# Vision tower with attention, experts, memory and pattern layers: batched rank search, split expert weights, early loads and new instruction orders

### Which function is being tuned?

```python
h = tok(x)                                        # patches @ W, class token, positions
h = h + attn(layernorm(h), ...)                   # causal linear attention, 8 heads, two-layer MLP
h = h + ffn(layernorm(h), ...)                    # 8 experts, top 2 of the router, quick gelu
h = h + memory(layernorm(h), ...)                 # 4-tap convolution, normed queries, decaying two-layer memory
h = h + patterns(layernorm(h), ...)
...
def patterns(x):                                  # per token
    input_acts = _gelu(x @ input_patterns.T)                     # 512
    input_repr = keep_only_top(input_acts, 64)
    process_acts = _gelu(input_repr @ process_input_weights.T)   # 256
    top_p_acts, top_p_idx = top_k(process_acts, 128)
    agg_value = softmax(top_p_acts) @ process_values[top_p_idx]
    output_acts = _gelu(agg_value @ output_input_weights.T)      # 512
    return keep_only_top(output_acts, 64) @ output_patterns
```

### Which lines change?

Five things are changed.

Experts: the small arrays are loaded first, then the up weights in eight pieces with a semaphore each, with the down weights behind the first piece. TensorE waits for the split of one expert's weights instead of all eight, ScalarE splits them after the first chunk's `x_hi`. Behind them the same queue loads the weights of the memory and the pattern stage, into tiles that are now claimed before the experts (`mem_in`, `pat_in` replace the semaphores of the two stages, and their own loads are gone).

```diff
+    def claim(self, mem):
+        self.x, self.decay, self.shift = self.sb("x", [P, TOK]), self.sb("decay", [P, L]), self.sb("shift", [P, L])
+        shapes = {"in": (P, NIN), "proc": (P, NIN // P * NPROC), "val": (P, NPROC // P * DPV), "ow": (DPV, NOUT),
+                  "out": (P, NOUT // P * D)}
+        self.pat_w = {n: self.sb(f"pat_w_{n}", list(shape)) for n, shape in shapes.items()}
+        self.taps, self.mem_w = self.sb("conv_taps", [P, TAPS + 1], mem), self.sb("mem_w", [P, 7 * P], mem)
+        self.mem_in, self.pat_in = self.sem("mem_weights_in"), self.sem("pat_weights_in")
...
+                for dst, src in ((router, dram["moe_router"]), (router_b, dram["moe_router_b"].to_broadcast([P, E])),
                                  (down_b, dram["moe_down_b"]), (up_b, dram["moe_up_b"])):
-                    sp.dma_start(dst[:, :], src).then_inc(s_w, 16)
+                    sp.dma_start(dst[:, :], src).then_inc(s_small, 16)
+                for e in range(E):
+                    piece = slice(e * PIECE, (e + 1) * PIECE)
+                    sp.dma_start(w_up[:, piece], dram["moe_up"][:, piece]).then_inc(s_up[e], 16)
+                    if e == 0:
+                        sp.dma_start(w_down[:, :], dram["moe_down"]).then_inc(s_down, 16)
+                sp.dma_start(core.taps[:, :], dram["mem_conv"]).then_inc(core.mem_in, 16)
+                sp.dma_start(core.mem_w[:, :], dram["mem_w"]).then_inc(core.mem_in, 16)
+                for name, tile in core.pat_w.items():
+                    sp.dma_start(tile[:, :], dram[f"pat_{name}"]).then_inc(core.pat_in, 16)
...
+                    pe.wait_ge(s["w_lo"], e + 1)
...
+                    if e == 0:
+                        pe.wait_ge(s_down, 16)
...
-                        pe.wait_ge(s["w_lo"], E)
...
-                        if not b:
-                            for e in range(E):
-                                piece = slice(e * PIECE, (e + 1) * PIECE)
-                                nc.scalar.copy(w_hi[:, piece], w_up[:, piece]).then_inc(s["w_hi"], 1)
                         act.wait_ge(s["xn"], j + 1)
                         at_least(act, s["up"], 16 * (j - 1))
                         nc.scalar.copy(x_hi[par][:, :], xn[par][:, :]).then_inc(s["x_hi"], 1)
+                        if not b:
+                            act.wait_ge(s_small, 16 * 4)
+                            for e in range(E):
+                                piece = slice(e * PIECE, (e + 1) * PIECE)
+                                act.wait_ge(s_up[e], 16)
+                                nc.scalar.copy(w_hi[:, piece], w_up[:, piece]).then_inc(s["w_hi"], 1)
```

```diff
-                    if b:
-                        pe.wait_ge(s["mask"], 6 * m + 3)
-                        scores(1)
                     if e:
                         if a:
                             pe.wait_ge(s["lnd"], 2 * n + 1)
                         else:
                             at_least(pe, s["rz"], c)
-                        mlp1(3, range(0, 4))
+                        mlp1(3, range(0, 2))
+                    if b:
+                        pe.wait_ge(s["mask"], 6 * m + 3)
+                        scores(1)
+                    if e:
+                        mlp1(3, range(2, 4))
...
-                    if there(b):
-                        act.wait_ge(s["ssq"], b + 1)
-                        at_least(act, s["rstd"], b)
-                        f(heads(lnv[:, :], 2), halves(SUMS), ACT.Ln, bias=core.eps).then_inc(s["lnv"], 1)
                     if there(e):
                         act.wait_ge(s["bounded"], e + 1)
                         at_least(act, s["rnorm"], e)
...
                         at_least(act, s["qn"], e)
                         f(rnorm[:, :], lnq[:, :], ACT.Exp, scale=-0.5, bias=core.ln1024).then_inc(s["rnorm"], 1)
                     if there(b):
+                        act.wait_ge(s["ssq"], b + 1)
+                        at_least(act, s["rstd"], b)
+                        f(heads(lnv[:, :], 2), halves(SUMS), ACT.Ln, bias=core.eps).then_inc(s["lnv"], 1)
...
-                    if there(c):
-                        pe.wait_ge(s["stored"], c + 1)
-                        at_least(pe, s["xn"], c - 1)
-                        project(core, CH[par], core.center, half_of(hT, c)).then_inc(s["ch"], 1)
                     if there(d):
                         pe.wait_ge(s["sq"], d + 1)
                         if there(j):
...
                         else:
                             pe.wait_ge(s["lnv"], d)
                         project(core, FIRST, core.mean, half_of(square[1 - par])).then_inc(s["ssq"], 1)
+                    if there(c):
+                        pe.wait_ge(s["stored"], c + 1)
+                        at_least(pe, s["xn"], c - 1)
+                        project(core, CH[par], core.center, half_of(hT, c)).then_inc(s["ch"], 1)
...
-                    if there(c):
-                        act.wait_ge(s["ch"], c + 1)
-                        at_least(act, s["ssq"], c - 1)
-                        f(heads(square[par][:, :], 2), halves(CH[par]), ACT.Square).then_inc(s["sq"], 1)
                     if there(d):
                         nc.scalar.preload_act_table_set("natural_log_exp_and_others")
                         act.wait_ge(s["ssq"], d + 1)
...
                         act.wait_ge(s["lnv"], d + 1)
                         at_least(act, s["xn"], d)
                         f(rstd[:, :], lnv[:, :], ACT.Exp, scale=-0.5).then_inc(s["rstd"], 1)
+                    if there(c):
+                        act.wait_ge(s["ch"], c + 1)
+                        at_least(act, s["ssq"], c - 1)
+                        f(heads(square[par][:, :], 2), halves(CH[par]), ACT.Square).then_inc(s["sq"], 1)
```

```diff
+                class Pick:
+                    def __init__(self, parts, steps_, cand, ladder, togo_, base, ranked, found):
+                        self.parts, self.steps, self.togo, self.base, self.ranked, self.found = parts, steps_, togo_, base, ranked, found
+                        self.rungs, self.cand = heads(ladder[:, :], NT), heads(cand[:, :], NT)
+                        self.here = heads(here[:, 0:NT * steps_], NT)
+                        self.both = both_[:, 0:2 * NT * steps_].rearrange("p (t n s) -> p t n s", t=NT, n=2)
+                    def equal(self):
+                        chain.after(self.ranked)
+                        self.equalled = chain.mark(tt(self.here, over(core.iota48[:, 0:self.steps], NT),
+                                                      self.togo[:, :].unsqueeze(2).to_broadcast([P, NT, self.steps]),
+                                                      ALU.is_equal))
+                    def products(self):
+                        chain.after(max(self.found[-1], self.equalled))
+                        tt(self.both[:, :, 0], self.here, self.rungs[:, :, 0:self.steps], ALU.mult)
+                        self.multiplied = chain.mark(tt(self.both[:, :, 1], self.here, self.rungs[:, :, 1:self.steps + 1],
+                                                        ALU.mult))
+                    def star(self):
+                        chain.after(self.multiplied)
+                        self.starred = chain.mark(v.tensor_reduce(self.cand[:, :, 8 * self.parts + 6:8 * self.parts + 8],
+                                                                  self.both, AX.X, ALU.add))
+                    def check(self):
+                        chain.after(self.starred)
+                        eighths = self.cand.rearrange("p t (q e) -> p t q e", e=8)[:, :, :, 7]
+                        star = self.cand[:, :, 8 * self.parts + 6].unsqueeze(2).to_broadcast([P, NT, self.parts + 1])
+                        return chain.mark(tt(checks[:, self.base:self.base + NT, 0:self.parts + 1], eighths, star, ALU.is_ge))
+                    def alone(self):
+                        self.equal()
+                        self.products()
+                        self.star()
+                        return self.check()
...
-                    chain.after(ranked)
-                    for t in range(NT):
-                        chain.after(found[t])
-                        v.scalar_tensor_tensor(out=stage_proc[t][:, 0:PROC_STEPS], in0=core.iota48[:, 0:PROC_STEPS],
-                                               scalar=togo[:, t:t + 1], in1=rung(t, 0, PROC_STEPS),
-                                               op0=ALU.is_equal, op1=ALU.mult, accum_out=star_proc[:, t:t + 1])
-                        starred.append(chain.mark(v.scalar_tensor_tensor(
-                            out=stage_proc[t][:, PROC_STEPS:], in0=core.iota48[:, 0:PROC_STEPS], scalar=togo[:, t:t + 1],
-                            in1=rung(t, 1, PROC_STEPS + 1), op0=ALU.is_equal, op1=ALU.mult,
-                            accum_out=cand_proc[t][:, 8 * COMBS + 7:8 * COMBS + 8])))
-                    for t in range(NT):
-                        chain.after(starred[t])
```

(102 more changed lines are left out.)

62 lines of the change are left out of this document (20 added, 42 removed).

### What did one profiled run look like?

The page is one execution under the profiler, slowest core; times in us unless marked ns, Lnnn a source line. Parts: engine busy times, 40 slices in busy tenths (PEclk is TensorE's granted clock), DMA queues, the critical chain, the costliest instruction groups (busy, mean ns, idle before and its releaser), DMA issues. The chain is left out here.

```text
span 3203.8 us, 54120 instructions
## 1 busy us (share of the span) xinstructions
PE 2750.4 (86%) x15668; PEld 2338.3 (73%) x15668; DVE 2234.1 (70%) x7895; ACT 1856.5 (58%) x3970; POOL 700.4 (22%) x936
## 2 busy tenths in 40 slices
PE   8799999999999997999999999868766766767666
PEld 6488888888888886999999999646544554545455
DVE  4366766766667663666666666573649999999996
ACT  1255555555565553444444444455558888888885
POOL 0034434434434342000000000005002222222221
PEclk9899999999999998999999999999977878888876
DMA  8323223232232231000000000000000000000000
GB/s 320 125 70 77 61 73 74 60 77 70 64 76 66 69 77 43 1 1 0 0 0 0 0 0 0 6 0 0 0 16 1 6 6 8 6 8 5 8 6 13
DMA packets 99367, 119.60 MB, mean 37 GB/s; under 512 B 18409, under 2 KB 93425, under 8 KB 98866
## 3 DMA queue, kind: packets, MB, share of 16 engines
q1 hardware_dynamic: 98818, 117.36, 13.3%
q10 hardware_dynamic: 432, 0.99, 0.1%
HBM read 38.06 MB, written 4.72 MB: 13 GB/s over the span
## 5 line engine op out<-in xcount | busy, mean ns | idle before, releaser
L1013 ACT ACTIVATE moe_gel<-banks,moe_up_b 128x384 f32<-128x384 f32 x384 | 220.8, 581 | 365.6 <-PE banks L932 365.3
L1069 DVE SCALAR_TENSOR_TENSOR moe_hid<-banks,moe_up_b,moe_gel 128x384 f32<-128x384 f32 x384 | 235.0, 617 | 211.2 <-ACT moe_gel L1013 211.2
L550 PE MATMUL banks<-att_u_hi,att_m_lo 128*128 128x288 f32 x1024 | 327.7, 320 | 2.0 <-DVE att_z L815 2.0
L551 PE MATMUL banks<-att_u_hi,att_m_hi 128*128 128x288 f32 x1024 | 301.8, 295 | 0.0
L552 PE MATMUL banks<-att_u_lo,att_m_hi 128*128 128x288 f32 x1024 | 301.4, 294 | 0.0
L940 PE MATMUL banks<-moe_w_down,moe_hid 128*128 128x128 f32 x2304 | 290.2, 276 | 1.2
L940 PEld LDWEIGHTS banks<-moe_w_down,moe_hid 128*128 128x128 f32 x2304 | 282.4, 191 | 5.7 <-issue 5.0
L930 PE MATMUL banks<-moe_x_hi,moe_w_lo 128*128 128x384 f32 x768 | 281.2, 366 | 4.0 <-POOL moe_x_lo L913 2.8
L932 PE MATMUL banks<-moe_x_hi,moe_w_hi 128*128 128x384 f32 x768 | 258.6, 337 | 0.0
L931 PE MATMUL banks<-moe_x_lo,moe_w_hi 128*128 128x384 f32 x768 | 258.3, 336 | 0.0
L499 POOL TENSOR_TENSOR att_zs<-att_z 128x576 f32<-128x576 f32 x128 | 201.4, 1595 | 184.8 <-ACT att_z L713 127.7
(11 more groups left out here) (347 smaller groups left out, 7542.4 us busy)
## 6 DMA issues: line engine op xcount, KB each, us to landing
x<-in_x SPq DMA_DIRECT2D x32, 858.0 KB, 4.6
att_kk<-att_k_hi SPq DMA_DIRECT2D x256, 72.0 KB, 2.1
att_kk<-att_k_lo SPq DMA_DIRECT2D x256, 72.0 KB, 2.1
att_qq<-att_q_hi SPq DMA_DIRECT2D x256, 72.0 KB, 2.1
att_qq<-att_q_lo SPq DMA_DIRECT2D x256, 72.0 KB, 2.1
out_tokens<-pat_final SPq DMA_DIRECT2D x24, 192.0 KB, 2.1
fold_w<-in_att_w SPq DMA_DIRECT2D x1, 2048.0 KB, 17.8
moe_w_up<-in_moe_up SPq DMA_DIRECT2D x1, 2048.0 KB
```

The costliest lines, as they stand in the source:

```text
L550: mm(out, w["m_lo"][:, m], u_hi[:, of_head(h)], start=h == 0, stop=False)
L551: mm(out, w["m_hi"][:, m], u_hi[:, of_head(h)], start=False, stop=False)
L1013: f(gel[c][:, :], bank[2 * c][:, 0:CHUNK], ACT.Gelu_apprx_sigmoid, bias=up_b[:, 4 * e + c:4 * e + c + 1]).then_inc(s["gelu"], 1)
L1069: v.scalar_tensor_tensor(out=hid[e % 2][:, c * CHUNK:(c + 1) * CHUNK], in0=bank[2 * c + 1][:, 0:CHUNK], scalar=up_b1[:, m:m + 1], in1=gel[ ...
```

### What were the times without the change?

| | before |
|---|---|
| median of 3 runs | 3203.3 us |
| the profiled execution | 3205.7 us, span 3203.8 us |
| mean granted TensorE clock, share of full speed | 0.929 |
| TensorE busy | 2750.4 us (86%) |
| VectorE busy | 2234.1 us (70%) |
| ScalarE busy | 1856.5 us (58%) |
| GpSimd busy | 700.4 us (22%) |

### What did the forecast say?

The prediction took VectorE to bound the pattern stage until ScalarE's load binds, and TensorE to be nearly full in attention. Its terms 45 + 9 + 10 + 12 + 12 + 4 = 92 us gave 3112 us, 8 in 10 between 3082 and 3155 us.

### Did it help?

The kernel now needs 2.8% less time.

The changed kernel takes 3112.74 us (median of 4 runs, 3109.72 to 3115.27) against 3201.89 us before (median of 4). The ratio is 0.9718, with a 95% interval of 0.97 to 0.9736: faster by 2.8%. The forecast was 3112 us. The total is met to the microsecond, its parts are not.

The account below looks back on a forecast made before the run.

Parts of the forecast that it names:

- forecast 45 us: Pattern stage: the batched rank search saves about 1.9 us of VectorE a window, 45 us over 24 windows.
- The first half: Pattern stage: VectorE, busy 636.32 of 640 us, is the limit, and batching saves about 1.9 us a window.
- ScalarE's 12% of slack: Pattern stage: ScalarE, loaded to 88% of the present window, should just follow the faster VectorE.
- the ways to end slower: Strongest: rank operations delay flags and window release, ScalarE's chain limits, new orders open equal waits; slower had chance 0.02.
- ScalarE's chain of 31 us a window: Pattern stage, part of the slower case: this chain turns out to be the real limit of a window.
- the price that it gave, 3215 us: Whole kernel: the time of the slower case, about 3215 us; chance of slower 0.02.
- forecast 12 + 12 + 4 us: New orders: filled waits save 12 us in attention, 12 us in the recall and 4 us in the convolution.
- forecast 9 + 10 us: Early loads: 9 us from TensorE's expert-load wait, 10 us from pattern weights and the start of the memory together.
- the 10 us: Loads: TensorE's 8.1 us wait for pattern weights goes, and a similar, smaller wait at the start of the memory.
- The sum as written: Whole kernel: 45 + 9 + 10 + 12 + 12 + 4 = 92 us saved, so 3112 us.

### Why the total was right and its parts were not

The main cause of the gain, from 3201.89 to 3112.74 us, is the new order of a few instructions in three stages, which TensorE, ScalarE and VectorE had spent waiting in a ring: with the three orders put back alone, and all else of the change kept, the kernel took 3181.73 us, so they are worth 69.0 us. With the rank search put back alone it took 3112.51 us: the largest edit is worth nothing that the kernel's time shows. What is left, some 20 us, is put down to the loads; no run has them alone.

**The pattern stage: forecast 45 us, measured 0.** The forecast said that VectorE, busy 99% of the time, bounds a window (one turn of the pattern stage's loop), that batching the rank search takes 1.9 us from it, and that ScalarE, at 88%, would follow. The first half held: VectorE's busy time per middle window, without the stall told below, fell from 31.5 us (477.40 of 480 us, in windows of 31.7 us) to 29.5 us (459.24 of 480 us in windows of 32.4 us, less 1.5 us), that is 2.0 us. The step that failed is ScalarE's 12% of slack. In a middle window before the change ScalarE was busy 28.0 us and idle 3.8 us, but this idle time was not free: nearly all of it was waiting for TensorE inside a ring (row maximum, exponentials, copy of the transposed weights, aggregation on TensorE, copies, process products on TensorE, activation, threshold rounds, next window). Before the change ScalarE waited for VectorE at the window's start in only 3 of 15 windows, for 1.2 us in all; that line of the waits would have told that two limits stood on top of each other (waits of ScalarE in 480 us before the change: total us, times, longest):

```profile
ACT pat_act_proc L1949 <- PE banks L1849: 32.7, 16, 2.3
ACT pat_aggT L2015 <- PE banks L1901: 12.0, 14, 1.9
...
ACT pat_neg_best L1998 <- DVE pat_best L2251: 1.2, 3, 0.5
```

The faster VectorE then did harm. It released TensorE 7 us ahead of ScalarE, so that TensorE's idle time moved from before the transposes to right before the aggregation, in the ring. After 4.8 us of idling the granted clock was 0.50 (1.2 GHz), and the aggregation and the products behind it took 2.7 us longer (2.82 and 3.35 instead of 1.52 and 1.99 us): windows of 32.4 us. With the idle time filled by matmuls of no use in the 16 windows of the loop, the kernel took 3092.54 us, 20 us less, at windows of about 30.9 us. That is the measured price of the cold stretch, up to the point where VectorE binds again. The Trainium skill, TensorE: Matmul & The Clock Gate, section "HAM oscillation — how this bites in real kernels", has the rule: a wait between bursts lets the clock fall, and each burst starts cold; this trace agrees. A wait that held TensorE back until ScalarE was there kept the aggregation warm and changed nothing (3113.57 us), as it put cold transposes into the ring.

The forecast had named the mechanism among the ways to end slower: ScalarE's chain of 31 us a window as the real limit. No row has the 31 us; ScalarE's windows measured 31.7 us before and 32.4 us after. That part came true, and with it the 45 us went; the price that it gave, 3215 us, needed new waits in the other stages too, which did not come.

**A second loss inside VectorE.** With the timing shifted, GpSimd's addition of the ramp (2.0 to 2.3 us) fell on VectorE's masking operations instead of its searches for maxima. One such operation per window took 2.03 instead of 0.48 us: all 19 additions between 2400 and 3000 us met a stretched operation, 17 of them this one, and in the kernel with the old search 1 of 19 did. The page counts it as busy. With the addition split into three, on top of the matmuls of no use, the excess shrank from 1.6 to 0.7 us a window, though the time did not measurably change (3091.61 against 3092.54 us). The Trainium skill, SBUF — State Buffer, section "SBUF: two separate sides", says that an operation of VectorE with two inputs in SBUF and one of GpSimd that reads SBUF lock each other out for a whole instruction. The trace agrees: the operations held up after the change have two tensor inputs, and the searches with one input were not held up. Two inputs are not the whole condition, though: in the kernel with the old search a TENSOR_SCALAR on three columns, with one tensor input, took 0.70 instead of 0.15 us and ended with GpSimd's addition.

**The orders: forecast 12 + 12 + 4 us (attention, recall, convolution), measured 69.0 us.** By the traces with and without the new orders it is 18.8, 32.6 and 18.1 us. The mechanism was right: a wait taken from the fullest engine of a stage is time gained. The sizes were not. In attention the whole wait for the masked scores (19.8 us) went, where 12 us were taken; TensorE was busy for the same 1173 us. In the recall the wait for the logarithm alone was 22.9 us, where 12 us were taken. TensorE's idle time fell by 26.4 us, and its busy time by 6.2 us with the same matmuls, as the granted clock rose from 0.93 to 0.97. A step, the distance between two logarithms, fell from 8.0 us (every fourth 9.7 us, with a stretch at a granted clock of 0.50) to 6.0 us. The convolution was taken at 4 us. There VectorE is the fullest engine, and its wait of 1.4 us a step for the norm went: its idle time fell from 20.1 to 3.1 us, that is 17 of the 18 us. A step fell from 6.7 to 5.2 us.

All these waits lay in rings. In the recall TensorE's sum of squares stood behind the centring, ScalarE's logarithm behind the square of the next block, and TensorE's next step behind the logarithm. In the convolution ScalarE waited 1.4 us a step for the variance, VectorE 1.4 us for the norm behind it, and TensorE 1.2 us for VectorE. These three are one delay seen from three engines and do not add up: cut at one place, all three went, and the step fell by 1.5 us. So the term that failed is the size of the orders: little over half of the waits in attention and recall, too little for a wait in the convolution that had no row, and nothing for the clock in the recall.

**The loads: forecast 9 + 10 us, about 21 us by the trace.** From attention's last matmul to the first gelu of the experts 28.0 us became 18.6, the start of the convolution fell from 18.0 to 10.8 us, and the first pattern matmul came 0.9 instead of 5.4 us after the stage's first VectorE instruction. With the orders put back alone, the kernel was 18.9 us faster than the kernel before that was measured beside it, and what differs between these two is the loads and the rank search. So this term held as a sum. Inside the 10 us the order was wrong: TensorE's wait of 8.1 us for the pattern weights went, but the stage began only 4.5 us earlier, while the start of the memory, forecast as the smaller one, gave 7.2 us.

So 45 us too much for the patterns and 41 us too little for the orders cancelled out. The forecast total was right by luck. (The sum as written, 92 us taken from 3203.3 us, gives 3111.3 us and not 3112 us.)

### What carries over to other kernels?

When a busy engine is relieved, ask for the ring behind it, not for the next busiest share: look at whether the other engine waits for the busy one at the loop's start at all. Short waits that follow each other around a ring are one delay seen from several engines: read what a new order can give on the fullest engine, as its idle time and the slow clock behind it, and do not add the others' waits. And look where TensorE's idle time will go: ahead of work that nobody waits for it is free, in the ring it also costs the slow clock behind it.

### What did the runs show of the hardware?

Useless work made the kernel faster: seven matmuls of 384 columns in each of 16 windows, 4.8 us of TensorE a window, brought 20 us (3092.54 against 3112.74 us). An operation that another engine holds up is shown as long and busy, not as waiting, so that VectorE's 96% after the change held 1.5 us a window in which nothing was done; the mean duration of one group over 15 windows (the masking of the weights, `pat_prob`, from 480 to 996 ns) gave it away. TensorE's busy time is no fixed load either: for the same 384 matmuls of the recall it was 105.3 us at a granted clock of 0.93 and 99.1 us at 0.97.
